# A transformer block in which TensorE multiplies the identity into an unread bank ahead of some of its waits

**Profiler page.** How to read it: one execution, slowest core, us unless ns; L and a number is a source line. 1 busy time by engine, 2 the same in 40 slices (tenths; PEclk the granted TensorE clock), 3 DMA queues, 4 the chain that set the end, 5 groups by cost and what they waited for, 6 DMA issues and landing times.

```text
span 1092.1 us, 22119 instructions
## 1 busy us (share of the span) xinstructions
PE 948.2 (87%) x6961; PEld 567.0 (52%) x6961; DVE 773.3 (71%) x1855; ACT 497.2 (46%) x817; POOL 363.9 (33%) x415
## 2 busy tenths in 40 slices
PE   3688998967798999899999899999898886899995
PEld 3457997643233444344444334444343354899864
DVE  5886767548977778586787677887778537667755
ACT  1123654410345556445655365655455531455521
POOL 6666644626101301003100014010300157655564
PEclk9698999988689999899999899999799878899998
DMA  9513554461020331201324003313000001455522
GB/s 305 187 51 113 170 153 122 131 152 48 11 49 1 105 65 37 56 3 51 73 47 89 5 1 96 73 28 64 3 3 2 2 30 46 143 164 160 152 74 65
DMA packets 84266, 85.42 MB, mean 78 GB/s; under 512 B 11732, under 2 KB 73444, under 8 KB 81700
## 3 DMA queue, kind: packets, MB, share of 16 engines
q1 hardware_dynamic: 50950, 55.28, 19.3%
q0 software_dynamic: 8192, 16.79, 5.3%
q10 hardware_dynamic: 25024, 12.06, 3.7%
HBM read 52.48 MB, written 37.45 MB: 82 GB/s over the span
## 4 chain that ended last, share of the span: by engine, by line
PE 48%; DMA 21%; issue 13%; DVE 10%; POOL 3%; DVEq 2%; POOLq 2%; ACT 1%; ACTq 0%; SPq 0%
PE banks L1715 11%; PE banks L1685 10%; DMA region_c<-sorted_y,pos 8%; PE banks L1698 8%; DMA region_a<-sorted_y,pos 5%; PE banks L1614 4%; PE banks L1627 4%; DMA region_b<-sorted_y,pos 4%; DVE nmax L1301 3%; DMA sorted_x<-region_b,pos 3%; PE banks L1688 2%; PE banks L1701 2%; PE banks L1751 1%; PE banks L1601 1%; ACT work L946 1%
## 5 line engine op out<-in xcount | busy, mean ns | idle before, releaser
L946 ACT ACTIVATE work<-banks 128x1024 f32<-128x1024 f32 (+3 forms) x384 | 298.2, 812 | 266.9 <-PE banks L1701 190.0
L1301 DVE TENSOR_REDUCE nmax<-banks 128x1 f32<-128x512 f32 (+3 forms) x432 | 275.5, 668 | 77.3 <-PE banks L1688 33.1
L1685 PE MATMUL banks<-ks,qs 75*128 75x512 bf16 (+3 forms) x576 | 185.3, 352 | 44.0 <-DVE nmax L1301 25.3
L1715 PE MATMUL banks<-work,vaug 128*9 128x512 f32 (+3 forms) x1536 | 169.5, 515 | 0.0
L1698 PE MATMUL banks<-qs,ks 78*128 78x512 bf16 (+3 forms) x576 | 160.5, 341 | 4.0 <-ACT work L946 3.8
L1685 PEld LDWEIGHTS banks<-ks,qs 75*128 75x128 bf16 x576 | 56.7, 101 | 192.0 <-DVE nmax L1301 93.2
L722 POOL DMA_INDIRECT sorted_x<-region_b,pos x128 | 127.3, 995 | 84.8 <-DMA sorted_x<-region_b,pos 44.1
L1301 DVE TENSOR_REDUCE nmax_late_keys<-banks 128x1 f32<-128x384 f32 (+3 forms) x176 | 111.4, 642 | 62.1 <-PE banks L1688 56.4
L1159 DVE SCALAR_TENSOR_TENSOR work<-work,banks 128x512 f32<-128x512 f32 x156 | 106.5, 685 | 68.2 <-ACT work L856 35.8
L1627 PE MATMUL banks<-region_c,work 128*128 128x128 f32 x736 | 98.5, 277 | 8.7 <-DVE work L1159 8.5
L1688 PE MATMUL banks<-maskb,identb 128*128 128x128 bf16 x512 | 105.1, 230 | 0.0
(11 more groups left out here) (173 smaller groups left out, 1201.7 us busy)
## 6 DMA issues: line engine op xcount, KB each, us to landing
xld<-sorted_x SPq DMA_DIRECT2D x92, 128.0 KB
sorted_y<-ysb ACTq DMA_DIRECT2D x92, 128.0 KB
qs<-q_scr SPq DMA_DIRECT2D x36, 192.0 KB
ks<-k_scr SPq DMA_DIRECT2D x36, 192.0 KB
q_scr<-qp SPq DMA_DIRECT2D x20, 256.0 KB, 3.3
k_scr<-kp SPq DMA_DIRECT2D x12, 256.0 KB, 3.2
region_c<-q_scr SPq DMA_DIRECT2D x12, 192.0 KB
region_c<-k_scr SPq DMA_DIRECT2D x12, 192.0 KB
```

The lines of the kernel that those rows point to most:

```text
L946: nc.scalar.activation(pT[s % 2][pair][:, :, 0:w], ps_s[pair][:, :, 0:w], ACT.Exp).then_inc(s_e, 1)
L1301: nc.vector.tensor_reduce(dst, ps_1[n % 2][:, 0:len(pieces) * w].rearrange("p (h j) -> p h j", j=w), axis=AXX, op=ALU.max, negate=True).th ...
L1685: last = mm(dst, qs[g][0:PASS1_ROWS, h, it * P:(it + 1) * P], ks[g][0:PASS1_ROWS, h, j0:j0 + w], start=True, stop=not diagonal)
L1715: last = mm(ps_o[32 * h:32 * h + VW, i0 - HALF * ih:HALF], vaug[:, jt, g * GH + h, :], pT[s % 2][h // 2][:, h % 2, 0:w], start=(jt == 0), ...
```

**Timings so far.**

| | before |
|---|---|
| median of 3 runs | 1083.49 us |
| the profiled execution's own time | 1094.18 us |
| its span in the profile | 1092.1 us |
| mean granted clock of TensorE | 0.932 of full |
| TensorE matmuls busy | 948.2 us (87%) |
| VectorE / ScalarE / GpSimd busy | 773.3 / 497.2 / 363.9 us |
| the chain that ended last, by engine | PE 48%, DMA 21%, issue 13%, DVE 10% |

**Computes.**

```python
x = x + 0.5 * ffn(layernorm(x))     # mixture of experts
x = x + attention(layernorm(x))     # 16 heads of 8, causal, a bias slopes[h] * key position
x = x + 0.5 * ffn(layernorm(x))     # the same experts again

# ffn, for each row:
gates = softmax(x @ router_w)                       # 14 routed experts
top_v, top_i = top_k(gates, 2)                      # two of them, gates normalised to 1
expert(e) = silu(rmsnorm(x) * rms_w[e] @ w1[e]) @ w2[e]     # 128 -> 256 -> 128
out = sum over the two of gate * expert(e) + the two shared experts
```

**Modification.** A helper `idle_products(n)` issues n products of the bf16 identity with itself into columns 0 to 127 of PSUM bank 3, signalling nothing. It is called at the head of the first expert layer (64 before the first transposes, with two waits ahead of them, and 16 before the third chunk's), in front of the pairs of both expert layers (56, behind a wait for the 26th scatter of the first group), in the first pass of the first heads (3 behind each of its last 5 banks and behind each of the 12 early banks of the next heads, then 32), and in front of each of the five steps that end attention (12, 8, 8, 8, 10). Nothing else is changed.

```diff
--- before.py
+++ after.py
@@ -182,6 +182,10 @@
 EARLY_EXPS = 5
 EARLY_RANKS = 4
 EARLY_PLACE = {5: (0, 1), 6: (2, 3, 4)}
+HEAD_IDLE, HALF_IDLE = 64, 16
+END_IDLE = [12, 8, 8, 8, 10]
+PAIRS_IDLE_AT, PAIRS_IDLE = 26, 56
+BANK_IDLE, ROWS_IDLE = 3, 32
 LAST_NORM_AT = 12
 assert HOLE_UNITS + len(UNIT_BANKS) == NH * CHUNKS - SHARED_OF[0]
 
@@ -1475,6 +1479,11 @@
                                 ).then_inc(s_rmsT, 1)
             pe.wait_ge(s_wready, 1)
 
+            def idle_products(n, bank=3):
+
+                for _ in range(n):
+                    mm(banks[:, bank, 0:P], identb[:, :], identb[:, :], start=True, stop=True)
+
             def transposes(f, c):
 
                 o = ffn[f]
@@ -1513,8 +1522,13 @@
 
             def head(f):
 
+                pe.wait_ge(s_c, 1)
+                pe.wait_ge(ffn[f].mv, 1)
+                idle_products(HEAD_IDLE)
                 transposes(f, 0)
                 for c in range(GC):
+                    if c + 1 == GC // 2:
+                        idle_products(HALF_IDLE)
                     if c + 1 < GC:
                         transposes(f, c + 1)
                     logits(f, c)
@@ -1636,6 +1650,9 @@
                 pe.wait_ge(o.pos, GROUPS)
                 pe.wait_ge(o.u, RING + shared)
                 pe.wait_ge(o.acc, shared // NH)
+                for sem_, count in moved(MOVES * SCATTERS[GROUPS * f], PAIRS_IDLE_AT):
+                    pe.wait_ge(sem_, count)
+                idle_products(PAIRS_IDLE)
                 for r in range(GROUPS):
                     pair_transposes(r, 0, 0)
                     pair_transposes(r, 0, 1)
@@ -1810,9 +1827,13 @@
                 first_pass(0, 0, 0, n)
                 if n in UNIT_BANKS:
                     late_unit(HOLE_UNITS + UNIT_BANKS.index(n))
+                if n > UNIT_BANKS[-1]:
+                    idle_products(BANK_IDLE)
             use(0, 0, len(START) - 1, "max", 0, 0)
             for n in range(EARLY):
                 first_pass(1, 0, 1, n)
+                idle_products(BANK_IDLE)
+            idle_products(ROWS_IDLE)
             pe.wait_ge(s_mrow, 16)
 
             pe.wait_ge(s_oz, 1)
@@ -1824,6 +1845,7 @@
                 steps(b, BODY_STEPS, USES)
             steps(BATCH - 1, LAST_STEPS, USES_LAST, True)
             for i, (_, _, _, name) in enumerate(END):
+                idle_products(END_IDLE[i])
                 use(0, len(START) + (BATCH - 1) * len(USES) + len(USES_LAST), i, name,
                     BATCH * UNITS - 1, 0)
```

**After the run.** Change in run time: +0.53%.

| | before | after |
|---|---|---|
| median of 33 runs each, taken in turn | 1091.81 us | 1095.40 us |
| lowest and highest | 1081.88, 1101.77 us | 1090.73, 1104.72 us |
| ratio, 95% interval | | 1.0053 (1.0033 to 1.0072) |
| the profiled execution's own time, its span | 1094.18, 1092.1 us | 1091.97, 1090.1 us |
| mean granted clock in the profile | 0.932 | 0.942 |

What follows compares the result with a forecast made beforehand. The products could gain only through TensorE's clock, with real critical-path matmuls running faster behind filled idle time. End 2.4, first pairs 1.2, second pairs 0.6 and first pass 0.8 summed to 5.0 us: 1078.5 us, range 1071 to 1085.

Steps and rivals of the forecast that it cites:

- the first pass: Attention's first pass: 32 products before the scores add 1.8 us, faster scores give back 2 to 3; 0.8 us net gain.
- The end of attention: Gaps before the steps ending attention: products hold the clock, saving 0.4 us on transposes, about 1.0 us on each projection.
- The pairs: Before both expert layers' first pairs: 56 products hold the clock; 1.2 us gained in the first layer, 0.6 in the second.
- The head: Head of the first expert layer: its products end before its data arrive, gaining about nothing.
- The strongest way to a slower kernel: Clock falls all the same: 46 products overrun the end's gaps by 1.5 us, 32 before first scores cost 3.5; about 1088.5 us.

**Why the prediction was wrong.**

The forecast was 5.0 us faster than 1083.49 us; measured was a ratio of 1.0053 (1.0033 to 1.0072), 1095.40 us against 1091.81 us; the means of all 33 runs of each are 3.3 us apart (1.0 to 5.6). Two terms recur below. "Half clock" is TensorE at 1.2 GHz, 0.50 in the profile. "At equal clock" means: all runs are put on lines of time against recorded mean clock (6.8 us less for every 0.01), and what is compared is the height of the lines; a clock gained where it is of no use counts as a cost there.

**The step that failed: the first pass.** In attention's first pass TensorE fills banks of scores whose maxima VectorE takes; behind the last bank come the first scores of the second pass, and then the first weighing (probabilities times values). The forecast said that the 32 products in front of the first scores add 1.8 us and that the faster scores give back 2 to 3 us, 0.8 us net gained. The 83 products of the first pass (3 behind each of 17 banks, then the 32) are instead the main cause of the slowdown. Alone in the kernel before they made it slower (1.0035, 1.0001 to 1.0069); with them alone removed from the changed kernel the ratio was 0.9986 (0.9955 to 1.0017), and the slowdown was gone. Two things were wrong in the step.

- What a faster clock gives back. The part removed 15 us at half clock between the first bank and the first weighing (24.2 us before, 9.2 us after), and the way from the one to the other shrank only from 54.9 to 53.5 us (53.8 to 55.0 us in the five profiles without any of its products). VectorE sets the pace there: it was busy for 14.2 of the last 16.3 us of that way before, and TensorE's waits there ended on its maxima. The forecast named that, and still paid itself for faster scores. The 1.4 us didn't last: in the changed kernel the clock was at half for 23.6 us between the first weighing and attention's third group of output transposes, against 14.5 us before, and that group started 1.3 us later than before.
- What products cost where nothing waits. In the kernel before TensorE went from the last early bank to the first scores without a gap. 32 products there are work in front of scores. With 96 in their place the first scores started 52.3 us behind the first bank, with 32 it was 48.2 us, with none 46.9 us; at equal clock 96 cost 4.7 ± 1.5 us more than none and 32 cost 2.1 ± 1.2 us more. All kernels with such products together have 1 of 69 runs under 1090 us, the other changed kernels 17 of 72.

How the loss comes about past the scores isn't settled. With 96 the first weighing came 1.7 us later than with none. With 32 it came no later (53.5 us behind the first bank, 54.1 us with none), so by what path the 32 cost time stays open. The profiles disagree on whether the products move the clock's later fall: the time at half clock behind the first weighing is 17 to 24 us in three profiles with the 32, 14 us in four and 24 to 33 us in three without, and 10 us with 96. And the 51 products behind the banks, alone, gave 0.9987 (0.9947 to 1.0027): no loss in the time, though +3.3 ± 1.2 us at equal clock, as a clock raised where VectorE sets the pace would show.

**The end of attention, 2.4 us: right where the clock falls.** The forecast was that products in the gaps of 0.7 us between the dependent steps hold the clock. From the last weighing to the last projection it was 10.13 us before, 7.88 us after and 7.87 us with the end's products alone: 2.25 us. The changed kernel's own profile doesn't prove it, as it lacks a fall of the clock at about 865 us, and a kernel without the end's products that lacked it too took 7.87 us. Of the nine profiles with that fall, the four with the products took 7.87 to 7.88 us, the five without 10.11 to 10.14 us. In the whole time of the kernel with the end's products alone the gain is hidden (1.0019, 0.9986 to 1.0053).

**The pairs, 1.2 and 0.6 us: the first not there, the second about as large.** The forecast was that 56 products in front of the expert layers' first pairs of tiles keep the clock up for them. In the first layer the products fitted the wait, but in the changed kernel's profile the clock fell at 93.8 us all the same, within the first pair. Its eight matmuls took 1.43 us instead of 1.92 us, the second pair's 1.90 us instead of 1.40 us, and the first output products started at 97.20 us in both profiles. The clock was held across the wait and lost right behind it. Of the other four profiles with these products two show the same, one a fall already within the wait, and one none at all. In the second layer the clock had fallen ahead of the products, and was back at full when the pairs began: from their first transposes to their first output products it was 4.07 us against 4.73 us before, and 4.07 to 4.36 us in five profiles with the products against 4.66 to 5.39 us in six without. With the pairs' products alone the ratio was 0.9996 (0.9953 to 1.0039), so in the whole time no gain shows.

**The head, nothing: right in its result.** The first transposes came 1.8 us later, the first pairs at 92.2 us as before, and alone the head gave 1.0003 (0.9961 to 1.0044). That its products would end before the data came was wrong: the clock was at half when they began, so some 35 of the 64 took 0.107 us each and the rest 0.056 us, 5.3 us in all.

**The strongest way to a slower kernel** was put at a fallen clock, under which the products overrun their gaps, with 1088.5 us. (Its 1.5 and 3.5 us go by 0.11 us for a product at half clock, which is what was measured; by its own 0.06 us doubled they would be 2.0 and 3.8 us.) The clock didn't fall at the end; the delay in front of the first scores was the part of it that came true, at full clock.

**The base.** 1083.49 us was the median of three runs; 33 runs give 1091.81 us, over 20 us of scatter. Without any effect of the change the time would have been 6.8 us above the stated range. Of the 16.9 us between the forecast time (1078.5 us) and the measured one, 8.3 us are the base, 5.0 us the gain that didn't come and 3.6 us the slowdown.

**Where the clock's gain went.** Over the runs the recorded mean clock rose from 0.932 to 0.939. On the line of all runs that is worth 4.6 us, yet the kernel is slower, so 6.8 us of cost or of worthless clock stand against it. In the two profiles 21.0 us less at half clock went with a span 2.0 us shorter. The Trainium skill, page "TensorE: Matmul & The Clock Gate", section "Terms", puts the penalty of throttled time at that time times one minus the clock's share, half of it here; by that the 21.0 us would have been an estimated 10.5 us. The measurement decides: on the line of all runs a microsecond at half clock costs 0.31 us (6.8 us for 0.01 of clock, which is 21.8 us at half over 1092 us), and between the banks and the first weighing under 0.1 us (1.4 of 15).

**What to carry to other kernels.**

Before filling a wait to hold TensorE's clock, ask two things of the same stretch: does TensorE wait there at all (if not, the filler is plain work), and does TensorE set the pace in the stretch behind it (if TensorE's waits there end on another engine, as on VectorE's maxima here, the clock is worth little: 1.4 us for 15 us less at half). Where both hold, as between the dependent steps that end attention, short fillers sized to the gap do what they should. And take the scatter of the runs before anything else: three runs of a kernel that spreads over 20 us say nothing of a half per cent. A line of time against the mean granted clock brings out small differences that medians of 12 runs can't, but counts clock gained to no use among the costs.

**What the runs showed of the hardware.**

- The time of one kernel follows its mean granted clock from run to run. In one series 35 runs of the kernel before went from 1084.0 us at 0.944 to 1103.9 us at 0.917 (correlation -0.94). The Trainium skill, page "TensorE: Matmul & The Clock Gate", section "Part 1: The HAM clock gate", says that the activity window runs free of the kernel, so that the same kernel meets the transitions at different points. The runs agree in that the clock's falls outside attention's loop differ between executions of kernels that are alike up to there (first fall at 34.3 to 37.4 us, 20 to 24 us long, in six of them).
- Inside attention's loop they don't differ: from the third group of output transposes to a group 27 on, it is 502.1 to 502.8 us in all eleven profiles, with the same three falls of the clock, 10.2, 10.2 and 17.1 us long.
- In these profiles the program starts at half clock, and the profile shows that stretch as 1.00, because its clock records begin with the first rise. With 64 products in front of the first transposes, each took 0.107 us up to 15.3 us and 0.056 us from there, and the first record, a rise to full, is at 15.33 us. In the four other kernels with these products the step and the first record, at 14.2 to 17.6 us, agree as well. Without them the first record is at 30.6 to 31.8 us. Timeline of TensorE before,

```profile
15.16 2.27 PE L1488 MATMUL banks<-ident,region_b 128*128 128x128 f32 x8 [5.77 <-DVEq L1016]
```

and after:

```profile
11.59 5.51 PE L1485 MATMUL banks<-identb 128*128 128x128 bf16 x64 [1.86 <-DVEq L1436]
16.93 1.04 PE L1497 MATMUL banks<-ident,region_b 128*128 128x128 f32 x8
```

The same eight transposes took 2.27 us before and 1.04 us after. The earlier full clock was not worth anything there: the kernel with the head's products alone gave 1.0003 (0.9961 to 1.0044).
